# Output projection of a gated delta-rule attention: the calls of the last four turns placed between the steps of a turn

### What is the reference?

```python
def step(S, inp):                       # per head, S is 128 x 128
    q_t, k_t, v_t, g_t, b_t = inp
    S = S * jnp.exp(g_t)[..., None]
    kv = jnp.einsum('bhk,bhkv->bhv', k_t, S)
    delta = (v_t - kv) * b_t[..., None]
    S = S + k_t[..., None] * delta[..., None, :]
    o_t = jnp.einsum('bhk,bhkv->bhv', q_t * scale, S)
    return (S, o_t)
...
o = o * jax.lax.rsqrt(jnp.mean(o * o, -1, keepdims=True) + NORM_EPS) * norm_w
o = o * jax.nn.sigmoid(gate)
return o.reshape(Bsz, Tlen, NH * DV) @ Wo.T    # the output projection
...
x = x + 0.5 * ffn(layernorm(x))
x = x + attn(layernorm(x))
x = x + 0.5 * ffn(layernorm(x))
```

### What was edited?

The seven calls of out_products of a turn stood together at the end of TensorE's order; now each of them stands at a place of its own within the turn, about every seventh step. The number, size and order of the matmuls among themselves are the same, and so are the waits within the calls. In the closing turn, in which turn_o is the only other step with work, all seven now stand ahead of turn_o. The orders of the other engines are not touched.

```diff
                 write_state(j - 1, 0)
+                out_products(j - 1, 0)
                 project(j - 1, XK, (3,))
...
                 level_x(j - 1, 3)
+                out_products(j - 1, 1)
                 turn_v(j - 1)
...
                 correct(j - 1, 3)
+                out_products(j - 1, 2)
                 products(j - 1, 3)
...
                 project(j, XV, (2,))
+                out_products(j - 1, 3)
                 project(j, XV, (3,))
...
                 predict(j - 1)
+                out_products(j - 1, 4)
                 read_state(j - 1, 3)
...
                 spread(j - 1, "bc_c", 0, coef, bc_c)
+                out_products(j - 1, 5)
                 turn_k(j - 1)
...
                 project(j, XQ, (0,))
+                out_products(j - 1, 6)
                 project(j, XQ, (1,))
...
                 turn_o(j - 1)
                 gate_rows(j)
                 solve(j, 0)
-                out_products(j - 1, 0)
-                out_products(j - 1, 1)
-                out_products(j - 1, 2)
-                out_products(j - 1, 3)
-                out_products(j - 1, 4)
-                out_products(j - 1, 5)
-                out_products(j - 1, 6)
```

### Where does the old version spend its time?

How to read it: one execution, slowest core, us unless ns; L and a number is a source line. 1 busy time by engine, 2 the same in 40 slices (tenths; PEclk the granted TensorE clock), 3 DMA queues, 4 the chain that set the end, 5 groups by cost and what they waited for, 6 DMA issues and landing times. The chain is left out here.

```text
span 2267.4 us, 100511 instructions; the slowest of 8 cores (2233.3 to 2267.4 us)
## 1 busy us (share of the span) xinstructions
PE 2060.8 (91%) x40520; PEld 1403.6 (62%) x40520; DVE 1821.6 (80%) x5563; ACT 1686.0 (74%) x5000; POOL 677.4 (30%) x1173
## 2 busy tenths in 40 slices
PE   6989999999999999999899999999998989897888
PEld 3445666666666666666666666666665656665653
DVE  7648989888888888898888888888888888896513
ACT  3378888888888788888878787878788888886211
POOL 4103333332333223333233333233333233331200
PEclk9877899999999798999989898989899999997679
DMA  4000000000000000000000000000000000002001
GB/s 143 1 15 17 3 18 3 18 4 18 3 3 18 3 18 3 19 3 18 3 8 14 3 18 3 19 3 18 3 18 3 18 4 3 3 3 79 3 1 42
DMA packets 15987, 33.90 MB, mean 15 GB/s; under 512 B 2716, under 2 KB 5544, under 8 KB 15144
## 3 DMA queue, kind: packets, MB, share of 16 engines
q1 hardware_dynamic: 15240, 26.17, 3.6%
q10 hardware_dynamic: 288, 1.31, 0.2%
HBM read 25.11 MB, written 2.36 MB: 12 GB/s over the span
## 5 line engine op out<-in xcount | busy, mean ns | idle before, releaser
L837 PE MATMUL h_ps_wide<-yT,wqkv 128*128 128x512 f32 x1152 | 637.8, 678 | 2.9 <-PEq L86 1.9
L1202 ACT ACT_TABLE_LOAD x321 | 411.8, 1283 | 5.6
L770 POOL TENSOR_TENSOR h_del<-h_u,h_del 128x512 f32<-128x512 f32 x64 | 109.1, 1704 | 1014.0 <-DVE h_del L1660 1014.0
L837 PEld LDWEIGHTS h_ps_wide<-yT,wqkv 128*128 128x128 f32 x1152 | 219.5, 213 | 171.7 <-issue 164.7
L1708 DVE TENSOR_SCALAR h_keys<-h_keys 128x512 f32<-128x512 f32 (+2 forms) x640 | 275.3, 453 | 11.6
L1742 DVE TENSOR_TENSOR h_keys<-h_keys,h_decay_up 128x512 f32<-128x512 f32 x384 | 259.6, 676 | 6.9 <-PE h_ps_low L962 1.2
L962 PE MATMUL h_ps_low<-h_keys 128*32 128x16 f32 (+1 forms) x6656 | 157.1, 199 | 26.6 <-ACT h_lower L1365 17.9
L988 PEld LDWEIGHTS h_ps_bt<-h_N,xl 32*32 32x32 f32 x8192 | 97.3, 114 | 120.1 <-issue 61.7
L1550 DVE SCALAR_TENSOR_TENSOR h_keys<-raw,conv_tab,h_keys 128x512 f32<-128x512 f32 x192 | 163.2, 850 | 2.2 <-ACT h_keys L1229 1.9
L1550 DVE SCALAR_TENSOR_TENSOR h_v<-raw,conv_tab,h_v 128x512 f32<-128x512 f32 x192 | 160.6, 836 | 5.4 <-ACT h_v L1229 5.3
L1433 ACT COPY h_w<-h_ps_chain 128x128 f32<-128x128 f32 x256 | 68.1, 266 | 116.5 <-PE h_ps_chain L1075 114.5
(11 more groups left out here) (235 smaller groups left out, 4885.8 us busy)
## 6 DMA issues: line engine op xcount, KB each, us to landing
wqkv<-in_wq SPq DMA_DIRECT2D x16, 256.0 KB, 2.7
wqkv<-in_wk SPq DMA_DIRECT2D x16, 256.0 KB, 3.4
wqkv<-in_wv SPq DMA_DIRECT2D x16, 256.0 KB, 3.9
yT<-in_wo SPq DMA_DIRECT2D x1, 4096.0 KB, 13.5
f_x<-in_x SPq DMA_DIRECT2D x2, 1024.0 KB, 11.6
f_w<-in_ffn_w SPq DMA_DIRECT2D x4, 256.0 KB, 4.3
f_x<-in_x SPq DMA_DIRECT2D x4, 256.0 KB, 7.7
x<-in_x SPq DMA_DIRECT2D x1, 1024.0 KB, 15.3
```

What stands on the lines that cost most here:

```text
L837: mm = pe.matmul(out[:, :], M["wqkv"][:, n % 2, x, t * P:(t + 1) * P], M["yT"][:, t, i * TT:(i + 1) * TT], start=(t == 0), stop=(t == sh.k ...
L1202: nc.scalar.preload_act_table_set(name)
```

### How fast was the old version?

| | before |
|---|---|
| median of 3 runs | 2281.08 us (2249.11 to 2315.16) |
| profiled execution | 2269.14 us, span of its slowest core 2267.4 us |
| spans of the 8 cores | 2233.3 to 2267.4 us |
| mean granted clock of core 0 | 0.890 |
| TensorE busy | 2060.8 us, 91% |
| VectorE busy | 1821.6 us, 80% |
| ScalarE busy | 1686.0 us, 74% |
| GpSimd busy | 677.4 us, 30% |

### Faster or slower?

Change in run time: -1.2%.

| | before | after |
|---|---|---|
| median of 20 runs | 2268.47 us (2249.11 to 2315.16) | 2242.52 us (2223.62 to 2307.54) |
| ratio after / before | | 0.988, 95% interval 0.985 to 0.991 |
| profiled execution, slowest core's span | 2267.4 us | 2223.6 us |
| spans of the 8 cores | 2233.3 to 2267.4 us | 2209.7 to 2223.6 us |
| start to the first changed place, median of 8 cores | 2102.2 us | 2102.4 us |

The account below looks back on a forecast made before the run. TensorE's order was taken to set the pace in the last four turns, about 100 of 2281 us. Gains of about 3, 4 and 4 us summed to 11, taken as 9, giving 2270 us, range 2240 to 2304.

Parts of the forecast that it names:

- the price of the clock: Last four turns: clock counted as block slow starts of 1.4 and 2.5 us, and as a risk of 36 us more.
- the slow start of two blocks: First and second turn: TensorE's block starts slowly (13.55 and 14.70 against 12.18 us); scattering gains 1.4 and 2.5 us.
- Filled waits: TensorE's waits take pieces of 1.74 us: 4 less 2 us in the first turn, 1.5 in the second, 2.5 in the third.
- Third and closing turn: After the last write 31.9 us become some 21.5, 10.4 less; five pieces lengthen the recurrence by 6.2; gain about 4 us.
- the closing part: Last write of the state to last heads' products: two pieces, gate rows, a block, turn_o and its followers, some 21.5 us.
- First two turns: First and second of the last four turns: filled waits and avoided slow starts gain about 3 and about 4 us.
- The rival named beside the forecast: Scattered pieces don't raise TensorE's clock from 0.50: 36 us more in three turns, about 2306 us; no chance of its own.
- The starting point: Whole kernel before the change, taken as 2281 us, with runs 66 us apart.

### Why was the prediction right on the side and wrong on the size?

The output projection's calls were spread over the turn; the forecast was a gain of 9 us (11 by its sum), to 2270 us, and the range of 2240 to 2304 us held the measured 2242.52, by 2.5 us. The range was wide because the runs before lay 66 us apart, and it was not worked out from the mechanism, so that it held says little for the account behind it. The measured gain was 1.2% (ratio 0.988, interval 0.985 to 0.991), some 27 us, three times the forecast. In the profiled executions the last four turns, from the first write of the state in them to the first product of the last two heads, fell from 120.1 to 87.1 us (medians of eight cores), and all that lies ahead of them was the same (2102.2 and 2102.4 us).

**Main cause: TensorE's clock.** With the calls scattered, the granted clock in the last four turns was 1.00 (2.4 GHz) nearly throughout; with a block at each turn's end it was 0.64, 0.69, 0.67 and 0.87 in the four parts (to the first write of the state of the second and of the third turn, to the last write, and from there to the end), because it fell to 0.50 (1.2 GHz) a few microseconds behind a block. So the same instructions kept TensorE busy for 103.2 us before and 79.0 after, 24 of the 33 us. Most of this isn't the moved work: out_products itself went from 55.3 to 52.8 us, all other matmuls (the recurrence, the block inverse and the rest) from 49.1 to 31.5, and 4 us are records that overlap. Two runs show that it is the scattered calls that hold the clock. With dead copies of the calls at the scattered places and the block back at the turn's end, 36.5 us of added matmuls lengthened the four turns by 3.2 us only (123.3 us) and left the kernel's time unchanged (ratio 1.000, interval 0.994 to 1.006); all other matmuls took 31.4 us there. With 26 of the 28 instructions of each turn left out, the clock was 0.50 to 0.64 in nearly every part of the turns, all other matmuls took 51.0 us, and the first turn took 28.0 us, against 27.5 with all of them. And with the seven calls in one block in the middle of the turn the four turns took 119.9 us, as with the block at its end: being spread is what counts.

The Trainium skill, "TensorE: Matmul & The Clock Gate", section "What's actually happening", says that the throttled state is the default and that TensorE's recent activity releases it, with two states at 1.2 and 2.4 GHz. By that rule work put between sparse steps can speed the steps up; the traces agree, with the same pair of matmuls at 0.80 us and at 0.49 us. The section "HAM oscillation — how this bites in real kernels" tells of bursts parted by waits for data in which the clock falls again. In the run with almost no output projection the clock was low without long waits: TensorE was busy for 24.11 of 28.10 us with its small matmuls, the longest wait was 1.11 us, and the granted clock was 0.53.

**The step that failed: the price of the clock was taken with one sign.** The prediction saw a clock of 0.50 in the stretches without a block and feared that the scattered calls would run at it: up to 36 us more. It priced the rest of the work at the durations it had before and allowed for the clock only the slow start of two blocks, 1.4 and 2.5 us. But both kinds of work share one clock, and the trace held the price of the recurrence at either level: a round of it took 4.55 us at 0.50 and 3.21 us at 1.00 in the same turn of the kernel before. The forecast term was 3.9 us; the shorter instructions were worth some 20.

**Filled waits: sized well, but for one reading.** The pieces of matmuls were to fill waits of TensorE, 4 - 2 us in the first turn and 1.5 in the second; idle time fell by 3.3 us (4.2 to 0.8) and by 1.0 us (4.0 to 3.0). In the third turn 2.5 was forecast, and idle fell by 2.5 us (4.1 to 1.6). The 6.9 us of idle time that the first of these started from belong to a stretch that begins 8.1 us ahead of the first write of the state, and so ahead of any call; behind it there were 4.2.

**Third and closing turn: right in kind, too small.** It was said that five calls would lengthen the recurrence by 6.2 us; it grew by 2.7 (11.9 to 14.5), since the recurrence itself ran at the full clock. It was said that the closing part, from the last write of the state on, would take 21.5 us; it took 20.4. The terms named for the 21.5 add up to 20.7; the last write itself, 0.80 us in the trace before, makes up the rest. That the part would be 10.4 us less came from one core, where the last two blocks happened to run at full clock (12.18 us each, the part 31.9 us); over the eight cores the part had taken 35.1, and the saving was 14.7. Together 12.0 us where 4 was forecast. The reason given for it, that the last head's norm (finish_scale) stood behind VectorE's add, which waited for the third turn's block, was a true reading of the order but not a gain by itself: with one block in the middle of each turn that wait was gone too, the closing part took 21.9 us, and the third turn 25.1 instead of 11.9, so the two took 47.0 us as before. With only the calls of these two turns scattered, the four turns took 108.6 us, 11.5 less than before.

**First two turns: 7 us forecast, 21.3 measured** (40.4 to 27.5 and 33.2 to 24.7 us), 17 of it by a shorter busy time (36.2 to 26.6 and 29.2 to 21.8 us).

The rival named beside the forecast, that scattered calls would run at half the clock, held for the first call alone, on two of the eight cores in full (3.62 us against about 1.9 for each later one) and on two in part.

**The starting point.** The forecast counted from 2281 us, the median of three runs; the median of twenty was 2268.47. The error in the start and the error in the gain both put the forecast too high, by 12.6 and some 18 us.

### What carries over to other kernels?

Before moving matmuls, read the granted clock of the stretches that they leave and that they enter, and price all of TensorE's work there at both levels, not only the moved part. Where a chain of small, dependent matmuls runs at 0.50, as here, large matmuls that have to be done anyway can be cheap between its links: in the first turn 26 of 28 instructions of 128x512 cost nothing, and in all four turns 104 of 112 cost 13.1 us (87.1 - 74.0), although they kept TensorE busy for 45.7. Gathered in a block, at the end of the turn or in its middle, they left the chain slow again a few microseconds behind it.

### What did the runs show of the hardware?

TensorE's clock stayed near 0.50 while the engine was busy for most of the time, not idle: with 26 of the 28 instructions of each turn's output projection left out, 24.11 us busy of 28.10 at a granted clock of 0.53. And added work could be repaid nearly in full: 84 more instructions of 128x512, 36.5 us at full clock, lengthened the four turns by 3.2 us and left the kernel at 1.000 of its time (0.994 to 1.006). No run here tells how few such matmuls would still hold the clock, since only all seven calls and a single product in a turn were tried.
